# Cross-attention and FFN on one core: x and the result laid out by partition

**Trace summary.** The page is one execution under the profiler, slowest core; times in us unless marked ns, Lnnn a source line. Parts: engine busy times, 40 slices in busy tenths (PEclk is TensorE's granted clock), DMA queues, the critical chain, the costliest instruction groups (busy, mean ns, idle before and its releaser), DMA issues.

```text
span 1741.5 us, 88634 instructions
## 1 busy us (share of the span) xinstructions
PE 1598.6 (92%) x36224; PEld 1191.2 (68%) x36224; DVE 1548.9 (89%) x4157; ACT 1282.7 (74%) x3137; POOL 1104.4 (63%) x1036
## 2 busy tenths in 40 slices
PE   2779999999999999999999999999999999999985
PEld 1567777776777776777776767777777777777662
DVE  6679999999998999999999999999999899998884
ACT  3667877777787777777877778777777787777652
POOL 0056766666666666666666667766666666666774
PEclk9899999999999999999999999999999999999996
DMA  5557778777777677677776777778778777776542
GB/s 164 198 168 220 249 222 237 222 230 231 224 237 233 218 234 226 214 240 221 238 235 216 227 233 227 244 217 246 218 225 240 216 223 241 230 232 195 179 130 73
DMA packets 164022, 377.66 MB, mean 217 GB/s; under 512 B 15008, under 2 KB 16032, under 8 KB 163616
## 3 DMA queue, kind: packets, MB, share of 16 engines
q1 hardware_dynamic: 163616, 371.96, 69.2%
HBM read 304.79 MB, written 67.11 MB: 214 GB/s over the span
## 4 chain that ended last, share of the span: by engine, by line
PE 58%; DVE 21%; issue 9%; DMA 9%; ACT 2%; POOL 1%; DVEq 0%; SPq 0%; POOLq 0%; ACTq 0%
PE work L508 9%; PE y L547 9%; PE qk L476 8%; PE turn L391 6%; PE turn L402 5%; DMA o_sb<-in_x 5%; DVE dec L909 4%; DMA out<-o_sb 3%; DVE bn L963 3%; DVE o_sb L1003 3%; PE arg L445 3%; PE work L488 3%; PE y L531 2%; PE y L545 2%; DVE am L1048 2%
## 5 line engine op out<-in xcount | busy, mean ns | idle before, releaser
L1143 POOL TENSOR_TENSOR x<-x,h_r 128x512 f32<-128x512 f32 x256 | 269.3, 1052 | 261.4 <-DVE x L955 146.0
L1156 POOL TENSOR_TENSOR x<-x,w_out 128x512 f32<-128x512 f32 x256 | 360.2, 1407 | 20.1
L1161 POOL TENSOR_TENSOR x<-x,o_sb 128x512 f32<-128x512 f32 x256 | 321.2, 1276 | 38.5 <-DMA o_sb<-in_x 38.2
L508 PEld LDWEIGHTS work<-c_first,dec 128*64 128x64 f32 x4096 | 264.7, 138 | 69.2 <-issue 69.0
L508 PE MATMUL work<-c_first,dec 128*64 128x65 f32 x4096 | 290.9, 224 | 12.2 <-issue 4.8
L508 PE MATMUL work<-c_sb,dec 128*64 128x65 f32 x4096 | 292.3, 224 | 2.4 <-issue 2.3
L508 PEld LDWEIGHTS work<-c_sb,dec 128*64 128x64 f32 x4096 | 264.7, 138 | 5.3 <-issue 5.3
L476 PE MATMUL qk<-qT,kT 64*64 64x128 f32 (+1 forms) x8192 | 236.0, 250 | 34.6 <-DVE dec L909 28.6
L547 PE MATMUL y<-w_ffn,zq 128*128 128x512 bf16 x1024 | 267.2, 384 | 0.0
L1003 DVE SCALAR_TENSOR_TENSOR o_sb<-y,s_out,x 128x512 f32<-128x512 f32 x256 | 190.4, 744 | 78.1 <-PE y L547 77.2
L613 ACT ACTIVATE dec<-arg 128x384 f32<-128x384 f32 x512 | 243.2, 475 | 19.4 <-PE arg L457 18.7
(11 more groups left out here) (120 smaller groups left out, 4547.8 us busy)
## 6 DMA issues: line engine op xcount, KB each, us to landing
c_sb<-in_ctx SPq DMA_DIRECT2D x128, 520.0 KB, 6.2
x_sb<-in_x SPq DMA_DIRECT2D x128, 512.0 KB, 5.1
kT<-in_keys SPq DMA_DIRECT2D x128, 512.0 KB, 6.6
o_sb<-in_x SPq DMA_DIRECT2D x128, 512.0 KB, 4.6
out<-o_sb SPq DMA_DIRECT2D x128, 512.0 KB, 3.1
c_first<-in_ctx SPq DMA_DIRECT2D x256, 130.0 KB, 5.3
w_ffn<-in_L_ffn_kernel SPq DMA_DIRECT2D x1, 512.0 KB, 10.1
w_out<-in_L_xattn_out_w SPq DMA_DIRECT2D x1, 256.0 KB, 11.7
```

What stands on the lines that cost most here:

```text
L508: last = mm(work_ps[rows, u, c * W:(c + 1) * W], heads_dec[:, slot * Q:(slot + 1) * Q], src, start=True, stop=True)
L1143: pl.tensor_tensor(h, h, h_r[:, t * NH:(t + 1) * NH].unsqueeze(2).broadcast_to([P, NH, DH]), ALU.mult).then_inc(h_normed[t].sem, 1)
L1156: pl.tensor_tensor(h, h, w_out[:, :], ALU.mult).then_inc(h_scaled[t].sem, 1)
L1161: pl.tensor_tensor(x1[:, b.k % 2, t, :], x1[:, b.k % 2, t, :], o_sb[:, b.k % 2, t, :], ALU.add).then_inc(x1_set[t].sem, 1)
```

**Timings so far.**

| | us |
|---|---|
| median of 3 runs | 1731.94 |
| lowest and highest of them | 1728.08, 1735.57 |
| the profiled execution | 1743.25 |
| its span, first to last instruction | 1741.5 |
| TensorE busy | 1598.6 |
| VectorE busy | 1548.9 |
| ScalarE busy | 1282.7 |
| GpSimd busy | 1104.4 |

**Task.**

```
h  = x + xattn(layernorm(x), ctx, ctx, gates, out_w)
q8 = (layernorm(h).astype(bf16) / s_in).astype(float8_e4m3fn)
k8 = (ffn_kernel / s_k).astype(float8_e4m3fn)
out = h + ((q8 @ k8) * (s_in * s_k)).astype(bf16) + bias
```

**Patch.** The host now hands over x as batch, partition, row tile, value (`by_partition`), so that a partition's two rows lie together in 4096 bytes; `out` has the same form, and the host turns it back. `rows_of` reads that form. No line of an engine's program is moved, and `x_sb`, `o_sb` and all that reads them stay as they were.

```diff
--- before.py
+++ after.py
@@ -54,10 +54,10 @@
                  c_ident, c_gsel, c_hsel, out):
     f32, bf16, fp8, i32 = mybir.dt.float32, mybir.dt.bfloat16, mybir.dt.float8e4, mybir.dt.int32
     ALU, ACT = mybir.AluOpType, mybir.ActivationFunctionType
-    B, S, E = x.shape
+    B, P_X, T, E = x.shape
+    S = T * P_X
     NH = gate_w.shape[3] // 2
     DH = E // NH
-    T = S // P
     C = E // P
     F = ffn_w.shape[1]
     R = GROUP * NH
@@ -286,7 +286,7 @@
         @block.sync
         def _(sp):
             def rows_of(t, b):
-                return t[bass.ds(b.k, 1), :, :].rearrange("o (t p) e -> p (o t) e", p=P)
+                return t[bass.ds(b.k, 1), :, :, :].rearrange("o p t e -> p (o t) e")
 
             def begin_x(b):
                 r = b.k % X_RING
@@ -1196,6 +1196,13 @@
     return {"c_ident": ident, "c_gsel": gsel, "c_hsel": hsel}
 
 
+def by_partition(x):
+
+    import numpy as np
+    B, S, E = x.shape
+    return np.ascontiguousarray(x.reshape(B, S // P, P, E).transpose(0, 2, 1, 3))
+
+
 def laid_out(ctx):
 
     import numpy as np
@@ -1228,7 +1235,7 @@
     from concourse.bass_utils import run_bass_kernel_spmd
 
     nc = bacc.Bacc("TRN2", target_bir_lowering=False, num_devices=1)
-    given = {"x": np.ascontiguousarray(inputs["x"])}
+    given = {"x": by_partition(inputs["x"])}
     given["ctx"], given["keys"] = laid_out(inputs["ctx_1024"])
     given["gate_w"], given["gate_b"] = gate_tables(*(inputs[f"L0_xattn_{gate}"] for gate in GATES))
     given.update({name: np.ascontiguousarray(inputs[name]) for name in INPUTS})
@@ -1240,4 +1247,5 @@
     args.append(nc.dram_tensor("out_0", given["x"].shape, mybir.dt.float32, kind="ExternalOutput").ap())
     build_kernel(nc, *args)
     r = run_bass_kernel_spmd(nc, [arrays], core_ids=[0])
-    return r.results[0]["out_0"]
+    done = r.results[0]["out_0"]
+    return np.ascontiguousarray(done.transpose(0, 2, 1, 3)).reshape(inputs["x"].shape)
```

**Effect.** Run time went down by 0.61%.

The changed kernel takes 1721.38 us (median; 1718.12 to 1730.42) where the kernel before takes 1731.59 beside it: a ratio of 0.9939, with a 95% interval of 0.9913 to 0.9965. The gain is 10.2 us, against a forecast of 4.1. Measured once more on another chip, it was 0.9927 (0.9898 to 0.9955). So the direction held, and the median lies in the range that was stated (1714 to 1743 us). The forecast gain itself (1.8 to 6.2 us) was too small by more than half.

The account below looks back on a forecast made before the run. The prediction held the kernel close to TensorE's own work, with gains only where late transfers idle it. 14 x 0.26 + 3 x 0.17 = 4.1 us off the 1731.94 median gave 1727.8 us, range 1714 to 1743.

Parts of the forecast that it names:

- C: Rival on loads in traffic: large pieces land later, each pair 2.0 us longer, 28 us more in all (1760); chance 0.12.
- B: Rival at loads meeting an empty queue: start shrinks with piece count, 6 to 15 us back, near 1720; chance 0.25.
- the sum: Savings on the path: 14 x 0.26 at store and reload pairs plus 3 x 0.17 at x loads, 4.1 us.
- D: Rival: transfers still cut at the old places, pieces not larger, time unchanged; chance 0.18 together with Rival A.
- The saving per transfer: Each x load, reload or store of 524,288 bytes takes 1.298 us instead of 1.383: 0.085 us saved.
- 14 pairs of store and reload: Places in the chain that ended last where a store precedes its reload; each was to save 0.26 us.
- the whole saving counts: At pairs and x loads, savings stay below the waits (1.2 and 0.5 us), so the transfer still arrives last.
- about 30 us: Sign at GpSimd's residual: its 38.2 us of waiting for the reload should fall to this.
- Rival A: No gain: VectorE's program or TensorE, 95% busy, is next to be late; time stays 1731.9; chance 0.18 with D.
- slow start: Lone load on an empty queue: start costs about 0.6 us, might halve with piece count; forecast took nothing for it.

Follow-up runs that it names:

- the first pair: First profiles of the kernel before and the changed kernel (all three transfers in 4096 byte pieces): ratio 0.9939, executions of 1743.25 and 1728.7 us.
- the second pair: Second profiles of the kernel before (ratio 1.0015) and the changed kernel (0.9927), neighbours on one chip: executions of 1725.58 and 1709.89 us.
- cut keys: Keys' load cut to 64 bytes a partition from the ninth batch on, in the kernel before (ratio 0.9918) and the changed kernel (0.9867).
- the store alone: Kernel before with only the store in 4096 byte pieces, both loads of x kept at 2048: ratio 0.9927.

**Why the prediction held, and where its size went wrong.**

*The direction and the range held.* The larger pieces landed sooner, no instruction moved, and C (large pieces land later in traffic) fell: `kT`, whose pieces did not change, lands after 6.5 us as before, and the loads with 4096 sooner than with 2048. But that 1721.38 lies between 1714 and 1743 is owed in part to luck: the forecast gain of 1.8 to 6.2 us meant 1725.7 to 1730.1, the range was wider to take in the spread and parts of B and C, and what came back, in the first pair nearly all of it, did so by another way than the sum's.

*D fell at once:* 114,464 packets on q1, where 114,460 were expected.

*The saving per transfer was mis-sized both ways.* Taken from filled stretches, 0.085 us for each of 384 transfers would have lowered q1's busy time by 33 us. It fell by 4 us in the first pair, and by 13 in the second (69.2% of 1723.9 to 69.1% of 1708.2). From issue to landing, though, the lone store saved 0.17 us, and in traffic the medians fell by 0.2 to 0.3 us. So the rate in filled stretches was not the time that a transfer took. The page's times to landing would not have given it beforehand either: they hold the place in the queue as well (`kT`, in pieces of 4096, 6.6 us).

The Trainium skill (DMA: Bandwidth & Descriptors, "Why small descriptors are slow (HBM only)") gives about 3% between the sizes, an estimate; the DMA engines' busy time fell by 0.3 and 1.1%, the lone store's time to landing by 6%. Neither is that figure.

*The places on the path were the wrong ones.* The sum stood on 14 pairs of store and reload in the chain. At them "the whole saving counts" and nothing anywhere else; that is the step that failed. GpSimd's wait for the reload, which should have come to about 30 us, was 41.4 in the first pair, and the gain stood in TensorE's stops (10.6 of 11.5 us in the same batches); in the second pair the wait did shrink, from 44.6 to 33.6, and the stops were 5.8 of 15.9. Taking most of the waits for the reload away (38.2 to 6.9 us) did not make the kernel faster, so here a wait on the chain was not a price that could be had back: TensorE's stops grew. The chain says what was last in one execution, not what is gained when it goes.

*A term was missing.* TensorE's stops ended by issue were in the waits before (23.7 us in the steady part) and "issue" held 9.0% of the chain; I priced neither, since I took only the rows that name a DMA. Of the 157 us that are 9.0% these stops are at most 23.7, but they moved with the change: they fell by 10.0 and 5.8 us in the two pairs.

*Rival A and rival B.* A had for it that TensorE's waits for `dec` need not shrink; they did not (28.6 to 28.3 us), but the gain came elsewhere on TensorE. B's time (1720) was hit, but not by its mechanism: a lone reload with 4096 lands after 3.7 us, inside what it took before (3.4 to 4.3), and its slow start is about as long. From 1682 to 1688 us after, in 40 slices of 0.15 us, the reload issued at 1682.76 moves 300 GB/s or less in its first nine busy slices in a row, 1.35 us, before it comes to 410:

```profile
GB/s 410 191 0 0 0 0 0 55 0 0 0 191 82 300 246 246 218 164 164 218 410 437 328 218 164 191 27 0 0 0 0 0 0 0 0 0 0 0 0 0
```

So in these loads the slow start did not go by the number of pieces.

*What stays open.* How the 10 to 12 us divide: in the same batches the stops are 10.6 of 11.5 us in one pair and 5.8 of 15.9 in the other, with cut keys 2.8 of 6.4, and why the busy time of the same matmuls fell (2.0, 5.8 and 2.4 us) is not known. Why the store alone gives as much as everything. And why the next block comes in time more often beside larger pieces: the profile does not show when a fetch was asked for.

The Trainium skill (the same page, "Queues, rings and completion order") says that a DMA engine goes round its queues packet by packet, where a packet is several descriptors and so need not be what the profile counts as one. By that a fetch would wait for one such packet of q1 at a time, and with as many descriptors to a packet, larger pieces would make that wait longer. The stops became shorter, so this is not the whole of it; no run here shows a fetch's wait by itself.

**What to carry to other kernels.**

Look for the stops that no semaphore explains, and count where in the engine's program they stand. Here, with 73,925 instructions on TensorE, they all stood where one fetched block of 256 ends and the next begins; the fetch shared the DMA engines with the data, and a change of traffic was worth as much there as at the transfers that it sped up, or more. A wait that stands on the chain is a price only if nothing else is late right behind it; an experiment that takes it away (more buffers) tells that only if the other waits are read again beside it. Set the same work of two traces side by side before dividing a gain. Here one piece a partition was the better layout, at no cost on the chip, and the store alone gave as much as all three.

**What the hardware showed that I had not expected.**

- Every steady stop of TensorE that no semaphore ended, 357 in fourteen traces, stood 2 to 4 instructions past a multiple of 256, 1.1 to 1.8 us after a packet of 16 KB on q8.
- The same kernel's executions differ by 1% on one chip (1719.04 to 1738.83 us for the kernel before), and TensorE's stops differ with them (23.7 and 14.7 us in two profiles). So a difference of 10 us was read only between neighbours on one chip.
- SP's issue of one DMA took 0.34 us for a store with two dimensions on both sides, 0.38 to 0.40 with three on the HBM side, and 0.58 to 0.61 with three on both.
- Moving a 512 KB load some 3 us earlier in the queue, with little waiting for it any more (6.9 us), went with stops of 32.2 us on TensorE (23.7 and 14.7 before) and cost 0.3%.
- Halving the pieces of three transfers (163,616 packets to 114,464 in all) lowered the DMA engines' busy time by 0.3 and 1.1% only.
